# A tanh recurrence with its neighbour layers in 32 slots per tile: second waits dropped, the post branch's down and gram products in an up bank, a few slots moved

## What was changed

It drops waits that another wait or the order of an engine's program already implies (all `free` lists of TensorE, `gram`, `glo`, `v` and `win` waits of ScalarE, single ones of VectorE and GpSimd). The post branch's down and gram products go to bank U[0] in place of DN. Several pieces change slot. The tests `isinstance(r, int)` are always true in this program and only go from the text.

```diff
+        down_bank = {"pre": DN, "post": U[0]}
 # SyncE: store of a tile
-                if k == 14 and last:
+                if k == 15 and last:
 # GpSimd
-                if k == 13 and traj:
+                if k == 14 and traj:
                     root(mag[:], mag2[:], p_half[:, 0:1], "mag2", "mag", n_b)
+                if k == 15 and first:
+                    g_low("post", n_a, 0)            # was slot 17
 ...
+                if k == 17:                          # vn was slot 16, ahead of the root of pre
+                    if pre:
+                        root(F["pre"]["rms"][:], F["pre"]["ss"][:], p_half[:, 0:1], "press", "prerms", n_pre)
+                    if traj:
                         after(pool, "c1", n_b)
-                        after(pool, "unit", n_b)
-                        after(pool, "v", n_b - 1)
                         nc.gpsimd.tensor_tensor(vn[:], unit[:], c1[:].to_broadcast([P, D]), ...
 # ScalarE
             def gelu_high(s, n, half):
                 after(act, s + f"up{half}", n)
-                after(act, s + "gram", n - 1)
 ...
             def gelu_full(s, n, half):
-                after(act, s + f"glo{half}", n - 1)
 ...
+                if k == 13 and first:
+                    gelu_high("post", n_a, 0)        # was 14
+                if k == 14 and traj:                 # Square of diff, was 13
+                if k == 15 and first:
+                    gelu_full("post", n_a, 0)        # was 16
+                if k == 16 and traj:                 # mw, was 15; its wait for v dropped
 ...
                 if k == 31 and traj:
-                    after(act, "win", n_b - 1)
                     high(v_hi[par][:], v[:], "v", "vhi", n_b, 1.0 / LO)
 # VectorE: sum_squares and ffn_out read down_bank[s] in place of DN
-                    if pre:
+                    if pre and r < 1:                # slot 0
                         stats(fp["bn"][:], tile_of(r + 1), "prebn")
 ...
-                if k == 12 and traj:                 # diff
+                if k == 13 and traj:
-                if k == 13 and last:                 # sum into X (x6)
+                if k == 14 and last:
                     after(dve, "n2ug", n_c)
-                    after(dve, "n2xb", n_c)
 ...
                 if k == 15 and traj:                 # magc, irec stay
+                if k == 16 and traj:                 # imag, was 15
-                    after(dve, "vn", n_b - 1)
 ...
+                if k == 31:
+                    if only is None and 0 <= r < TILES - 2:
+                        stats(fp["bn"][:], tile_of(r + 2), "prebn")
 # TensorE
             def input_copy(r, k):
-                after(pe, "guess", r * STEPS + k)
-                after(pe, "xi16", r + 1)
+                if r == 0:
+                    pe.wait_ge(S["xi16"], 1)
+                else:
+                    pe.wait_ge(guess_ready, r * STEPS)
 ...
-            def up(s, n, i, readers):
+            def up(s, n, i):
                 b, part = i // 2, i % 2
+                if s == "post" and i in (0, 4):
+                    after(pe, f"preg{i // 4}", min(n + 2, TILES))
                 if i == 0:
                     after(pe, s + "a_lo", n)
-                if i in (0, 4):
-                    free([(name + str(i // 4), m) for name, m in readers])
 ...
-            def down(s, n, i, readers):
+            def down(s, n, i):
-                if i == 0:
-                    free(readers)
                 if i in (0, 4):
                     after(pe, s + f"glo{i // 4}", n)
-                mm(DN[:, 0:P], F[s]["g_parts"][:, b, part, :], down_w[:, b * D:b * D + D], i == 0, i == 7)
+                mm(down_bank[s][:, 0:P], F[s]["g_parts"][:, b, part, :], down_w[:, b * D:b * D + D], i == 0, i == 7)
 ...
-            def transpose(src, need, made, n, readers):
-                free(readers)
+            def transpose(src, need, n, made):
                 after(pe, need, n)
                 nc.tensor.transpose(T, src, id32[:]).then_inc(S[made], 1)
 ...
                 if k == 0 and first:
-                    free([("posty", r - 1), ("prey", r + 1)])
-                    if isinstance(r, int):
+                    if r == TILES:
                         after(pe, "hlo", r * STEPS)
 ...
-                    transpose(F["pre"]["xs"][:], "prexs", "prexsT", r + 2,
-                              [("x5", r - 2), ("v", r - 2), ("xnlo", r + 1), ("ulo", r - 2)])
+                    transpose(F["pre"]["xs"][:], "prexs", r + 2, "prexsT")
                 if k == 7 and first:
-                    transpose(F["post"]["xs"][:], "postxs", "postxsT", r,
-                              [("prea_lo", r + 2), ("x5", r - 2), ("ulo", r - 2)])
+                    if pre:
+                        after(pe, "prea_lo", r + 2)
+                    transpose(F["post"]["xs"][:], "postxs", r, "postxsT")
 ...
+                if k == 18 and first:
+                    for i in range(4):
+                        down("post", r, i)           # was 20
-                if k in (20, 21) and first:
-                    for i in range(4 * k - 80, 4 * k - 76):
-                        down("post", r, i, [("prey", r + 2)])
 ...
+                if k == 21 and first:                # stands behind slot 22 in the text; slots rule
+                    for i in range(4, 8):
+                        down("post", r, i)
```

More of the change, by code:

```diff
@@ L225, in moves @@
                     sp.dma_start(emb_before[BATCH:P, :], emb[p][0:P - BATCH, :]).then_inc(S["shift"], 16)
-                    if isinstance(r, int) and r == 2:
+                    if r == 2:
                         sp.dma_start(emb_before[0:BATCH, :], emb[p][0:BATCH, :]).then_inc(S["shift"], 16)
@@ L333, in fill @@
                     g_low("pre", n_pre, 1)
-                if k == 13 and traj:
+                if k == 14 and traj:
                     root(mag[:], mag2[:], p_half[:, 0:1], "mag2", "mag", n_b)
-                if k == 16:
+                if k == 15 and first:
+                    g_low("post", n_a, 0)
+                if k == 16 and r == 0:
+                    root(gsm[:, 2:3], gsm[:, 0:1], p_half[0:GUIDES, 0:1], "gprep", "gps", 2)
+                if k == 17:
+                    if pre:
+                        root(F["pre"]["rms"][:], F["pre"]["ss"][:], p_half[:, 0:1], "press", "prerms", n_pre)
                     if traj:
                         after(pool, "c1", n_b)
-                        after(pool, "unit", n_b)
-                        after(pool, "v", n_b - 1)
                         nc.gpsimd.tensor_tensor(vn[:], unit[:], c1[:].to_broadcast([P, D]),
                                                 ALU.mult).then_inc(S["vn"], 1)
[L343 to L349, removed]
+                if k == 18 and r == 0:
                     root(gscale[:], gmax2[:], p_half[:, 0:1], "gprep", "gps", 6)
@@ L354, in fill @@
                     root(ln_r[:], ln_mv[:, 2:3], p_mhalf[:], "lnve", "lnr", n_pre)
-                if k == 22 and isinstance(r, int) and r == 0:
+                if k == 22 and r == 0:
                     bias_parts()
@@ L379, in step @@
                 cols = slice(BATCH * k, BATCH * k + BATCH)
-                if isinstance(r, int) and r == 0 and k == 0:
+                if r == 0 and k == 0:
                     act.wait_ge(S["xi"], 1)
@@ L424, in fill @@
                     gelu_full("pre", n_pre, 1)
-                if k == 13 and traj:
+                if k == 13 and first:
+                    gelu_high("post", n_a, 0)
+                if k == 14 and traj:
                     after(act, "diff", n_b)
                     nc.scalar.activation(sq_junk[:], diff[:], ACT.Square, accum_out=mag2[:]).then_inc(S["mag2"], 1)
-                if k == 14 and first:
-                    gelu_high("post", n_a, 0)
-                if k == 15 and traj:
+                if k == 15 and first:
+                    gelu_full("post", n_a, 0)
+                if k == 16 and traj:
                     after(act, "mag", n_b)
-                    after(act, "v", n_b - 1)
                     nc.scalar.activation(mw[:], mag[:], ACT.Tanh, scale=2.0).then_inc(S["mw"], 1)
-                if k == 16 and first:
-                    gelu_full("post", n_a, 0)
                 if k == 17 and first:
@@ L455, in turn @@
                 n, side = (r, par) if k + 1 < STEPS else (r + 1, 1 - par)
-                if not isinstance(n, int) or 0 <= n < TILES:
+                if 0 <= n < TILES:
                     foresee(n, side, (k + 1) % STEPS)
@@ L521, in sum_squares @@
                 after(dve, s + "gram", n)
-                nc.vector.scalar_tensor_tensor(f["junk"][:], DN[:, P:3 * P], 1.0, dmask[:], ALU.mult, ALU.mult,
+                nc.vector.scalar_tensor_tensor(f["junk"][:], down_bank[s][:, P:3 * P], 1.0, dmask[:], ALU.mult, ALU.mult,
                                                accum_out=f["ss"][:]).then_inc(S[s + "ss"], 1)
@@ L539, in ffn_out @@
                 after(dve, s + "rs", n)
```

(109 more changed lines are left out.)

## The computation

```python
# ffn: rms norm -> ternary up -> exact gelu -> rms norm -> ternary down (gram gives the second norm's sum of squares)
x = x + 0.5 * ffn(layernorm(x), w_up, w_down)                  # "pre"
x = x + rnn(layernorm(x), Wi, bi, Wh, bh)                      # h = tanh(xt + h @ Wh.T + bh), 1024 steps, one after another
x = x + 0.5 * ffn(layernorm(x), w_up, w_down)                  # "post", "first"
x = x + 0.5 * expert_layer(layernorm(x), ...)                  # the kernel applies norms, ln_g and ln_b
x = x + trajectories(layernorm(x), guides)                     # differences of neighbours, magnitudes, 64 guides: "traj"
x = x + 0.5 * expert_layer(layernorm(x), ...)                  # "last"
# x: 4 x 1024 x 128, float32
```

## Where the time went without the edit

| quantity | value |
|---|---|
| median of 3 runs | 739.87 us (739.84 to 740.03) |
| profiled execution | 739.27 us, span 737.5 us |
| PE busy (matmul) | 565.2 us, 77% |
| VectorE busy | 546.4 us, 74% |
| ScalarE busy | 490.4 us, 67% |
| GpSimd busy | 324.8 us, 44% |

### Its profile

The page is one execution under the profiler, slowest core; times in us unless marked ns, Lnnn a source line. Parts: engine busy times, 40 slices in busy tenths (PEclk is TensorE's granted clock), DMA queues, the critical chain, the costliest instruction groups (busy, mean ns, idle before and its releaser), DMA issues. The chain is left out here.

```text
span 737.5 us, 23013 instructions
## 1 busy us (share of the span) xinstructions
PE 565.2 (77%) x7139; PEld 386.4 (52%) x7139; DVE 546.4 (74%) x3208; ACT 490.4 (67%) x3650; POOL 324.8 (44%) x595
## 2 busy tenths in 40 slices
PE   3677788888787788887888888787888888788631
PEld 2455555555555555555555555555555555555410
DVE  5456887777787877777787777778877778787664
ACT  1567767777776677777666777766677777667610
POOL 2233544445544444554444445544444554444342
DMA  6000000000000000000000000000000000000000
GB/s 183 8 2 5 7 5 9 9 9 9 9 10 5 5 9 10 10 8 10 5 8 7 10 10 8 10 9 6 5 9 9 10 8 10 6 5 9 9 7 11
DMA packets 15597, 9.13 MB, mean 12 GB/s; under 512 B 1330, under 2 KB 15348, under 8 KB 15476
## 3 DMA queue, kind: packets, MB, share of 16 engines
q1 hardware_dynamic: 15476, 7.67, 3.8%
HBM read 3.48 MB, written 2.10 MB: 8 GB/s over the span
## 5 line engine op out<-in xcount | busy, mean ns | idle before, releaser
L391 ACT ACTIVATE guess<-ZP 128x4 f16<-128x4 f32 x1024 | 176.2, 172 | 164.6 <-PE ZP L857 159.8
L857 PE MATMUL ZP<-h_near,wh_low 128*128 128x4 f16 x1023 | 193.4, 189 | 119.2 <-ACT h_near L385 114.3
L857 PEld LDWEIGHTS ZP<-h_near,wh_low 128*128 128x128 f16 x1023 | 109.7, 107 | 276.9 <-ACT h_near L385 239.8
L475 DVE TENSOR_TENSOR h_lo<-HF,guess 128x4 f16<-128x4 f32 x1024 | 163.2, 159 | 114.8 <-ACT HF L384 92.9
L857 PE MATMUL Z<-guess,wh_parts 128*128 128x4 f16 x3069 | 225.2, 166 | 0.0
L857 PE MATMUL Z<-h_lo,wh_low 128*128 128x4 f16 x1023 | 178.2, 174 | 1.5 <-DVE h_lo L475 1.5
L385 ACT ACTIVATE h_near<-Z 128x4 f16<-128x4 f32 x1024 | 177.8, 174 | 0.0
L857 PEld LDWEIGHTS Z<-guess,wh_parts 128*128 128x128 bf16 x3069 | 176.5, 110 | 0.0
L384 ACT ACTIVATE HF<-Z 128x4 f32<-128x4 f32 x1024 | 164.1, 160 | 1.1 <-PE Z L857 0.3
L857 PEld LDWEIGHTS Z<-h_lo,wh_low 128*128 128x128 f16 x1023 | 106.2, 104 | 2.2 <-DVE h_lo L475 1.9
L310 POOL TENSOR_TENSOR n_r<-n_mv,p_mhalf 128x1 f32<-128x1 f32 x64 | 34.8, 544 | 137.5 <-DVE n_mv L495 137.5
(11 more groups left out here) (194 smaller groups left out, 1383.7 us busy)
## 6 DMA issues: line engine op xcount, KB each, us to landing
result<-X SPq DMA_DIRECT2D x32, 64.0 KB, 1.6
emb_before<-emb SPq DMA_DIRECT2D x32, 62.0 KB
X<-x SPq DMA_DIRECT2D x3, 512.0 KB, 7.2
emb_before<-emb SPq DMA_DIRECT2D x32, 2.0 KB
X<-x SPq DMA_DIRECT2D x1, 448.0 KB, 4.1
w<-w_up_t SPq DMA_DIRECT2D x1, 256.0 KB, 2.9
w<-w_down_t SPq DMA_DIRECT2D x1, 256.0 KB, 3.3
wmats<-window_mats SPq DMA_DIRECT2D x1, 192.0 KB, 5.5
```

The lines of the kernel that those rows point to most:

```text
L391: nc.scalar.activation(guess[par][:, cols], ZP[:, cols], ACT.Tanh).then_inc(guess_ready, 1)
L475: nc.vector.tensor_tensor(h_lo[par][:, cols], HF[:, cols], guess[par][:, cols], ALU.subtract).then_inc(hlo_ready, 1)
L857: return nc.tensor.matmul(dst, stationary, moving, start=start, stop=stop, skip_group_check=True)
```

## Timing with the edit

Run time went down by 2.7%.

The changed kernel takes 720.09 us (median of 4 runs, 719.85 to 720.37) against 739.86 us (4 runs) for the kernel before: a ratio of 0.9732, 95% interval 0.9716 to 0.9749, or 19.8 us. The forecast was 723 us in a range of 714 to 733.

A forecast was written before the change was run, and what follows sets the result against it. The recurrence over TensorE, ScalarE and VectorE bounds the kernel, with 1.15 us of delay in each 21.31 us round. Gains of 0.64 us less 0.08 us, net 0.56 us x 31 = 17 us, give 723 us, range 714 to 733.

The forecast's parts named there:

- the forecast's mechanism: Four of five waits ahead of the pre transpose's weight load go, so transpose, copy and low part come some 0.14 us earlier.
- Price of a wait: On TensorE ahead of the pre transpose's weight load: 0.17 us idle put down to issue, about 0.035 us a wait.
- The round that the forecast read: The round whose step with the pre branch's transpose lasted 0.79 us, with ScalarE idle 0.32 us for the transpose.
- Transposes: Dropped waits give back 0.17 us a round at pre (this step and the next), 0.10 each at post, unit, xn.
- Statistics leaving slot 0: Where the statistics leave slot 0, 0.08 us a round comes back.
- Dots and down products: At the dots and the down products, 0.09 us a round comes back.
- Later magnitudes: GpSimd's root one slot later, its VectorE reader still in slot 15: the reciprocal holds one step up by about 0.08 us.
- The sum: Per round, 0.64 us taken back less 0.08 us cost: net 0.56 us, times 31 rounds, 17 us.
- The gelus moved forward: The gelus at their earlier place fit the step as before.
- The bank: Bank U[0] for the post branch removes waits that were mostly satisfied.
- The other side: Wait issue hides behind the loop, nothing comes back, later root costs 0.1 us a round: 743 us; slower given 0.04.

## Looking back

### Why the prediction was right, and where its steps missed

The main cause of the 19.8 us is the issue of waits that were already met, ahead of the four fp32 transposes of each round on TensorE. With these lists dropped alone the kernel took 724.45 us (15.4 us less), and with as many repeated, surely met waits put into the changed kernel it took 736.85 us (16.8 us more). The way to the end is short: TensorE issues the waits, the transpose comes later, ScalarE idles for its result, and guess, HF and h_near of the loop stand behind that copy in ScalarE's program; the low part on VectorE then comes late too and delays h_lo of the next step. That was the forecast's mechanism, and its direction held.

- **Price of a wait.** The forecast took 0.035 us from the idle time ahead of one load that is put down to issue. Emptying the lists takes away 390 waits over the run (fewer in the first rounds) and 15.4 us, 0.039 us each; the repeated waits are 13 in each of 32 rounds, 416 in all, and cost 16.8 us, 0.040 us each. So the mean was about right, but a wait has no fixed price. In the traces of these kernels the transpose's load starts 0.02 us behind the loop's last load with one wait ahead of it, 0.07 us with two or three and 0.18 us with four or five (medians over the rounds): by the lengths of the recurrence steps, two waits dropped ahead of post gave 0.110 us a round, four ahead of pre 0.116. Nor is every further wait an instruction of its own, as the description of the kernel before has it: the 390 waits took 211 instructions with them, the 416 brought 224. These counts come out if the operation carries one wait itself and each further instruction two. The round that the forecast read was also not a usual one: there the load came 0.27 us behind, against 0.18 in most. The Trainium skill says in Perfetto Trace Analysis, Identifying Dependency Chains, that an instruction which waits on several engines may have further instructions inserted ahead of it for the added conditions. The trace agrees, with 743 instructions fewer after the change.
- **Transposes, 0.17 us (pre) and 0.10 us each (post, unit, xn) a round.** Measured: 0.116, 0.110, 0.157 and 0.158. Pre was too large because the step read for it lasted 0.79 us, while the mean of that slot is 0.70 and came down to 0.64, not 0.63. Unit and xn were too small: their steps came down to the 0.63 us of the undisturbed loop, the one with the low part behind the transpose too. The four terms were forecast at 0.47 and gave 0.54.
- **Statistics leaving slot 0, 0.08 us: wrong.** With the moves alone the step behind slot 0 stayed at 0.719 us. What shortened it was one wait of ScalarE ahead of the copy into v_hi: with that wait alone dropped it fell to 0.662 us, and the kernel took 737.46 against 739.49 us. The forecast blamed the statistics without asking what released VectorE's low part v_lo, which waits for that copy and stands ahead of h_lo. That 0.056 us came back at this place all the same is luck.
- **Dots and down products, 0.09 us together.** The dots gave nothing (0.681 to 0.685 us); the down products gave 0.110 (0.744 to 0.634), and by the move, since the moves alone gave the same.
- **Later magnitudes, a cost of 0.08 us.** Measured 0.11: the reciprocal that waits for GpSimd's root holds one step up, as forecast, but only by 0.03; the larger part, 0.08, is a step later, where the test of the magnitudes (imag) has gone from slot 15 to slot 16, with three more operations behind it. In the changed kernel, VectorE after the root (GpSimd, first line):

```profile
359.57 0.54 POOL L311 TENSOR_TENSOR mag<-mag,p_half 128x1 f32<-128x1 f32 x1 [0.66 <-ACT sq_junk L426]
...
360.14 0.15 DVE L629 TENSOR_SCALAR magc<-mag 128x1 f32<-128x1 f32 x1 [0.24 <-POOL mag L311]
...
360.53 0.29 DVE L634 SCALAR_TENSOR_TENSOR imag<-mag,irec 128x1 f32<-128x1 f32 x1
...
360.75 0.15 DVE L637 TENSOR_TENSOR mwg<-mw,igscale 128x1 f32<-128x1 f32 x1
...
360.84 0.16 ACT L383 ACTIVATE HF<-Z 128x4 f32<-128x4 f32 x1
360.86 0.29 DVE L639 TENSOR_SCALAR unit<-diff,imag 128x128 f32<-128x128 f32 x1
...
361.06 0.15 DVE L641 TENSOR_SCALAR c<-mwg 128x1 f32<-128x1 f32 x1
361.12 0.15 DVE L470 TENSOR_TENSOR h_lo<-HF,guess 128x4 f16<-128x4 f32 x1
```

  Four operations stand ahead of `h_lo`, which starts 0.28 us behind HF; two steps earlier it was 0.19.
- **Not forecast: the difference, one slot later.** Its input comes by a DMA that is late in a few rounds. In the profile of the kernel before, three rounds of 27 lost 0.5 to 0.6 us each there, as this row of VectorE shows:

```profile
239.78 0.38 DVE L629 TENSOR_TENSOR diff<-emb,emb_before 128x128 f32<-128x128 f32 x1 [0.68 <-DMA emb_before<-emb]
```

  One slot later three rounds lose about 0.2 us and the others nothing: a mean of 0.07 us at slot 13 goes, and 0.02 comes in at slot 14.
- **The sum.** Forecast 0.64 - 0.08 = 0.56 us a round; measured 0.65. That it came so near is in part luck, since the terms missed both ways. The gelus moved forward cost nothing (the steps behind slots 13 and 15 are 0.63 us). The bank was not timed apart from the slots.
- **The other side.** The forecast's way to 743 us was that the issue of waits hides behind the loop. It does at most places: 498 instructions dropped elsewhere gave 1.8 us, and a single one of ScalarE's gives all of that.

### What to carry to other kernels

In a loop whose engines wait for each other, count the waits (and the instructions that carry them) ahead of each piece that another engine needs at once, and drop those that the order already implies; at a piece with slack the same waits cost nothing, so look for the consumer that idles, not for the number of waits. When a row looks like the cause of a late step, ask what released it: here the low part on VectorE was late because of one wait on ScalarE. Before you take a term from one round, read the same step in a few others: the one read here was 0.09 us longer than the mean.

### What the runs showed of the hardware

- Waits that are met still cost: 0.04 us each on average ahead of a transpose on TensorE, 0.06 us for a single one ahead of a copy on ScalarE.
- The cost does not grow evenly with the number of waits. A transpose's load started 0.02 us behind the loop's last load with one wait ahead of it, 0.07 us with two or three, 0.18 us with four or five, in the kernel before, the changed kernel and the runs with lists emptied or waits repeated. Several waits can share an instruction: 13 waits of a round made 7.
- The gains add up nearly without overlap: 15.4 (waits of the transposes) + 1.8 (other waits) + 1.9 (moves) = 19.1 of 19.8 us, and each slot has the same length in every kernel that has the same edit there, to about 0.01 us (slots 13 and 14, where a DMA decides, apart).
